# A graph layer, sparse attention and an MLP on one core: W3 and W4 loaded ahead of x, the MLP's first rows turned inside the drain, and a block of ones on TensorE at the start

## The chip, the cores and the metric

The kernel runs on one NeuronCore of a Trainium2 chip. The metric is the device time of one execution in microseconds (us); of several runs the median is taken. Engines: PE (TensorE, matrix products and transposes through an identity), DVE (VectorE), ACT (ScalarE), POOL (GpSimd) and SP (SyncE, which here only issues DMAs).

## The reference

The input x has 128 graphs of 64 nodes with 384 features. Cut to what matters:

```python
# graph layer on n = layernorm(x), adj as both masks
att = (n W1' + b1)(n W2' + b2)' / 28
fusion = softmax(mask0(softmax(mask0(att)) * softmax(mask0(6 adj))))
g1 = (fusion n) W3' + b3
g2 = (softmax(mask1(att)) g1) W4' + b4
x1 = x + g1 + g2
# second layer on hid = layernorm(x1)
normed = ln(hid, g1, b1); scores = sigmoid(normed Wr + br)
attn = softmax(q k' / sqrt(32)) v Wo + bo          # used for the 10 lowest scores of 64
mix = (normed + scores * pooled) Wm + bm           # used for the others
h = hid + where(picked, attn, mix)
out = x1 + h + gelu(ln(h, g2, b2) W1f + bf1) W2f + bf2
```

## The kernel before

The 8192 rows are cut into G = 16 groups of 512 rows (T = 4 tiles of 128 rows; the 384 features are C = 3 chunks of 128). A float32 product that has to be exact is written as three products of fp32r parts (`PRODUCTS`: high·high, low·high, high·low); the helper `split` issues 9 matmuls for one output tile. ACT makes a high part by a copy, DVE the low part by a subtraction.

The program has four phases, and each engine has its own copy of them, written out by hand; within an engine the instructions run in the order of the text, and semaphores order the engines against each other.

- `opening` folds the weights. PE computes Wa = W1·W2 (L1786), turns W3 and W4 (`turned`, L1779), makes small bias vectors with products of one column (`by_feature`, L1772), computes W3·W4 (L1805) and a bias row from it (L1809, L1810), and then transposes the first group's normalised rows (`xt`, L1447, which needs `xn`) and computes t = XT·Wa (`queries_t`, L1420, `xt` and `wa` as inputs). ACT and DVE take each product apart (`high`, `low`). `xn` comes from `x_stats` and `x_rows` on DVE with a power on POOL between them. The loads are issued by SP in this order: W1 and W2 in thirds, x of group 0, W3, W4, adj, then the second layer's weights.
- `both(a, b, nxt, far)` works on the graph layer of one group and the attention of the group before it, for all groups in the middle.
- `drain(a, b)` is the end of that: group a = 15 has no next one to overlap with. It has a second set of banks and tiles, `final` (SV and y_last in the rows stand for its `nh`, `kT` and `y`). In it the MLP's weights are split (`w1_high`, `w1_low`, `w2_high`, `w2_low`), and the MLP's first group of rows is loaded (SP), normalised (`normalise`, `scale_rows` into n2, which is named v_sb), turned on PE (`turn`, L301), scaled and split (`turned_high` on ACT, `turned_low` on DVE), and multiplied by the first slices of W1f (`up`, L313).
- the MLP over all groups: for each of FC = 12 slices, `up` (L313), gelu on ACT, `split_hidden` on DVE, and `down` (L455). `UP_AHEAD` is the number of slices of `up` that the drain has done already.

In the drain, the attention of the last group is the chain `picked_queries` (PE) → `queries` (DVE, L1165, writes q_blk) → `attn_logits` (PE, L1588) → `logits` (DVE) → exp (ACT) → `probabilities` (DVE, L1184) → `prob_t` (PE, L1595) → three times `probable_rows` (PE, L1611, each with a copy by ACT into U; called u rows) → `contexts` → `context_rows` → `row_take` (DVE, L1190) → `scatter` → `merge` (DVE, L1196), whose end is `h_ready`.

## Time and profile before

| | |
|---|---|
| median of 3 runs | 1797.98 us (1796.44 to 1798.53) |
| profiled execution, its own time | 1796.08 us |
| its span, first to last instruction | 1794.1 us |
| PE busy | 1762.3 us |
| DVE busy | 1134.9 us |
| mean granted clock of PE | 0.989 |

The span begins with the first instruction and ends with the last. A granted clock of 1.00 is 2.4 GHz, 0.50 is 1.2 GHz. "Busy" says that an engine had an instruction under way, not that it ran at its full rate.

### The profile page before, as it was taken

Reading aid. Unit: us, or ns where it says so; the run is one execution under the profiler, and the core shown is the slowest. Engines: PE = TensorE matmul, PEld = TensorE weight load, DVE = VectorE, ACT = ScalarE, POOL = GpSimd, SP = SyncE. Lnnn points to the kernel's source line nnn. Section 1 sums busy time; section 2 is a strip of 40 time slices with the busy share of each in tenths; the row PEclk is TensorE's granted clock in tenths of the full one; section 3 lists DMA queues with packets and bytes.
Section 4 is the critical chain, followed back from the end, with each engine's and each line's share of the span. In section 5 each row is a group of like instructions: output and inputs, shape, how many; then the busy total and the mean of one; then the engine's idle time right before and its main releaser. Section 6 shows DMA issues by size and latency. Waiting matters only on the chain.

```text
span 1794.1 us, 34282 instructions
## 1 busy us (share of the span) xinstructions
PE 1762.3 (98%) x13365; PEld 1500.9 (84%) x13365; DVE 1134.9 (63%) x2739; ACT 653.8 (36%) x1271; POOL 72.4 (4%) x71
## 2 busy tenths in 40 slices
PE   7999999999999999999988999999999999999999
PEld 5788878788787788787766999999999999999998
DVE  3787878878788787787775544544444444444543
ACT  2555454454544454444543222212222222222221
POOL 3000000000000000000000000000000000000000
PEclk8999999999999999999998999999999999999999
DMA  5101111111111111111312011111110111111010
GB/s 150 60 19 39 57 49 44 36 45 48 56 38 47 43 38 56 38 56 36 124 54 71 19 46 43 53 53 53 53 50 20 35 53 53 53 53 53 31 40 18
DMA packets 66839, 88.84 MB, mean 50 GB/s; under 512 B 12066, under 2 KB 66340, under 8 KB 66788
## 3 DMA queue, kind: packets, MB, share of 16 engines
q1 hardware_dynamic: 64880, 87.63, 14.5%
q0 software_dynamic: 560, 0.29, 0.1%
q8 instruction: 36, 0.59, 0.1%
q10 hardware_dynamic: 1348, 0.21, 0.1%
q14 instruction: 15, 0.12, 0.0%
HBM read 50.37 MB, written 37.75 MB: 49 GB/s over the span
## 4 chain that ended last, share of the span: by engine, by line
PE 92%; ACT 5%; DVE 1%; issue 1%; DMA 1%; SPq 0%; POOL 0%; ACTq 0%; DVEq 0%
PE bank L1420 27%; PE bank L313 22%; PE bank L455 22%; PE bank L1611 3%; PE bank L1515 2%; PE bank L1640 2%; PE bank L1577 2%; PE bank L1588 2%; PE bank L1472 1%; ACT xt_f L656 1%; PE bank L1622 1%; PE bank L301 1%; ACT xt L655 1%; PE bank L1528 1%; ACT kT L728 1%
## 5 line engine op out<-in xcount | busy, mean ns | idle before, releaser
L455 PE MATMUL bank<-w2s,hid 128*128 128x384 f32 x2304 | 437.1, 337 | 2.1 <-issue 2.1
L455 PEld LDWEIGHTS bank<-w2s,hid 128*128 128x128 f32 x2304 | 404.5, 188 | 16.0 <-issue 2.7
L391 ACT ACTIVATE kT<-bank,hb 128x512 f32<-128x512 f32 x192 | 132.2, 689 | 631.0 <-PE bank L313 631.0
L326 DVE CAST hid<-kT 128x512 fp32r<-128x512 f32 x192 | 82.1, 428 | 416.2 <-ACT kT L391 416.2
L313 PE MATMUL bank<-nht,w1s 128*128 128x512 f32 x864 | 216.3, 395 | 0.0
L313 PEld LDWEIGHTS bank<-nht,w1s 128*128 128x128 f32 x864 | 160.6, 188 | 30.5 <-issue 0.6
L313 PE MATMUL bank<-wk,w1s 128*128 128x512 f32 x576 | 149.5, 394 | 0.0
L328 DVE TENSOR_TENSOR hid<-kT,hid 128x512 fp32r<-128x512 f32 x192 | 133.0, 693 | 6.6
L313 PEld LDWEIGHTS bank<-wk,w1s 128*128 128x128 f32 x576 | 106.6, 187 | 17.5
L1420 PE MATMUL bank<-w3t,xt 128*128 128x384 f32 x576 | 116.6, 347 | 0.0
L1420 PEld LDWEIGHTS bank<-w3t,xt 128*128 128x128 f32 x576 | 98.1, 188 | 18.3 <-issue 16.5
L1420 PE MATMUL bank<-w43t,xt 128*128 128x386 f32 x576 | 112.8, 345 | 0.0
L1420 PE MATMUL bank<-nht,wk 128*128 128x512 f32 x432 | 111.2, 401 | 0.0
L1420 PE MATMUL bank<-xt,wa 128*128 128x512 f32 x432 | 107.3, 399 | 2.6 <-ACT xt_f L656 2.6
L1420 PE MATMUL bank<-wmr,nht 128*128 128x386 f32 x576 | 105.2, 339 | 0.0
L1420 PEld LDWEIGHTS bank<-wmr,nht 128*128 128x128 f32 x576 | 101.8, 188 | 0.5
L1420 PEld LDWEIGHTS bank<-w43t,xt 128*128 128x128 f32 x576 | 99.3, 188 | 3.4
L1420 PEld LDWEIGHTS bank<-xt,wa 128*128 128x128 f32 x432 | 78.9, 188 | 20.0 <-issue 2.8
L1420 PEld LDWEIGHTS bank<-nht,wk 128*128 128x128 f32 x432 | 78.5, 188 | 16.3 <-issue 0.6
L313 PE MATMUL bank<-wmr,w1s 128*128 128x512 f32 x288 | 82.8, 396 | 0.0
L663 ACT ACTIVATE v_sb<-bank,cols 128x512 f32<-128x512 f32 x48 | 33.1, 690 | 126.9 <-PE bank L1420 126.9
L313 PEld LDWEIGHTS bank<-wmr,w1s 128*128 128x128 f32 x288 | 54.0, 187 | 13.1
(280 smaller groups left out, 2371.5 us busy)
## 6 DMA issues: line engine op xcount, KB each, us to landing
x_in<-in_x SPq DMA_DIRECT2D x16, 768.0 KB, 4.7
x_scratch<-x SPq DMA_DIRECT2D x16, 768.0 KB, 3.5
hid<-h_scratch SPq DMA_DIRECT2D x16, 768.0 KB, 4.6
x<-x_scratch SPq DMA_DIRECT2D x16, 768.0 KB, 6.2
...
```

What stands on the lines that cost most here:

```text
L313: mm = nc.tensor.matmul(bank[4 + m % 2][:, :], W1S[a][:, c, m * P:(m + 1) * P], NT2B[odd][b][c], start=(c == 0 and i == 0), stop=(c == C - ...
L326: nc.vector.tensor_copy(HID[0][:, m % R3, :], hid_f[:, m % R3, :]).then_inc(mlp["h_hi"], 1)
L328: nc.vector.tensor_tensor(HID[1][:, m % R3, :], hid_f[:, m % R3, :], HID[0][:, m % R3, :], ALU.subtract)\
L391: nc.scalar.activation(hid_f[:, m % R3, :], bank[4 + m % 2][:, :], ACT.Gelu, bias=hb[:, m:m + 1]).then_inc(mlp["gelu_done"], 1)
L455: mm = nc.tensor.matmul(bank[t][:, 0:D], HID[a][:, k % R3, ts], W2S[b][:, k, :], start=(k == 0 and i == 0), stop=(k == FC - 1 and i == 2))
L663: nc.scalar.activation(t_f[:, m, :], bank[T_BANK[m]][:, :], ACT.Identity, bias=cT[:, m:m + 1]).then_inc(q["t_taken"], 1)
L1420: mm = nc.tensor.matmul(out, lhs[a][c], rhs[b][c], start=(c == 0 and i == 0), stop=(c == C - 1 and i == 2))
L1515: mm = nc.tensor.matmul(bank[X1_BANK[t]][parts(i), 0:D], TNF[:, t, i * L:(i + 1) * L], SV[:, t, i, :], start=True, stop=True)
L1577: mm = nc.tensor.matmul(w.bank[Q_BANK][:, m * GB * K:(m + 1) * GB * K], WQ[:, c, tile(m)], selT[:, c, :, 0:PICKS], start=(c == 0), stop=(c ...
L1588: mm = nc.tensor.matmul(w.bank[LG_BANK][f * S:f * S + HQ * K, b * L:(b + 1) * L], q_blk[:, b, of:of + HQ * K], w.kT[:, at:at + L], start=( ...
L1611: mm = nc.tensor.matmul(w.bank[U_BANK[2 * c + i]][:, t * H * K:(t + 1) * H * K], w.nh[r, t, tile(c)], pT[r, t, :, 0:HQ * K], start=True, s ...
L1640: mm = nc.tensor.matmul(w.bank[POOL_BANK][t * S:t * S + PICKS, 0:D], ctxT[:, c, t * PICKS:(t + 1) * PICKS], WO[:, c, :], start=False, stop ...
```

## The change

It has two parts that don't touch each other.

In the opening, SP issues W3 and W4 ahead of x; the constants' load gets a semaphore of its own; PE first multiplies a block of ones 18 times into a bank that is not read; W3 is turned right behind Wa; x's transposes stand ahead of W3·W4, which goes to other banks (4 to 6); DVE makes x's statistics behind the low parts of Wa and W3; and the clearing of `scat`, `pool_w` and `q_blk` goes from POOL to DVE.

In the drain, the first group's h is loaded into `res` (named nh) instead of `h_in` (named hid), behind the last u rows of b; `normalise` and `scale_rows` stand around the merge of b; the turn and `up` 0 stand around the last group's logits, `up` 1 ahead of its contexts, and a third slice, `up` 2, at its end (UP_AHEAD = 3); the low parts of W2f's slices are made in one go behind the probabilities; and `mixed(a, (2,))` goes ahead of `prob_t(b)`.

```diff
-        W2_AHEAD, UP_AHEAD = 6, 2
+        W2_AHEAD, UP_AHEAD = 6, 3
+        def rows_in(g):
+            return res if isinstance(g, int) and g == 0 else h_in
...
@@ SP opening @@
+                        chunked(gnn_raw["w3"], gW3, "w3_loaded")
+                        chunked(gnn_raw["w4"], gW4, "w4_loaded")
                         sp.dma_start(x_in[:, :, :], x_g[0]).then_inc(q["x_loaded"], 16)
-                        chunked(gnn_raw["w3"], gW3, "w34_loaded")
-                        chunked(gnn_raw["w4"], gW4, "w34_loaded")
...
@@ SP drain @@
-                        sp.wait_ge(q["y_ready"], G * T)
+                        sp.wait_ge(q["u_rows_mm"], 3 * (b + 1))
+                        sp.wait_ge(h_stored, 16 * (G - 2))
+                        sp.dma_start(res[:, :, :], h_g[0]).then_inc(mlp["h_loaded"], 16)
+                        sp.wait_ge(q["hid_ready"], G)
                         sp.wait_ge(q["x1_stored"], 16 * G)
-                        sp.wait_ge(h_stored, 16 * (G - 2))
-                        sp.dma_start(h_in[:, :, :], h_g[0]).then_inc(mlp["h_loaded"], 16)
...
@@ ACT drain @@
+                        act.wait_ge(mlp["small_loaded"], MLP_SMALL)
+                        for c in range(C):
+                            turned_high(act, 0, 0, c)
                         exp_logits(a, final)
+                        w2_high(act, 3)
                         pt_take(a, final)
                         for c in range(C):
                             u_rows_take(a, c, final)
-                        act.wait_ge(mlp["small_loaded"], MLP_SMALL)
-                        for c in range(C):
-                            turned_high(act, 0, 0, c)
                         ctx_take(a, final)
-                        w2_high(act, 3)
...
@@ DVE, ahead of all @@
+                    nc.vector.memset(scat[:, :, :], 0.0)
+                    nc.vector.memset(pool_w[:, :, :], 0.0)
+                    nc.vector.memset(q_blk[:, :, :], 0.0).then_inc(q["ones_set"], 1)
...
@@ PE opening @@
+                        pe.wait_ge(q["ones_set"], 2)
+                        for i in range(18):
+                            nc.tensor.matmul(bank[7][:, 0:P], ones, ones, start=True, stop=True)
```

The first place is PE's opening. The rows are PE's instructions in program order with their shapes: `raw_w` are the raw weights, `cst` the identity, `kT` holds the ones. Before:

```order
L1786 MATMUL bank<-raw_w 128x384 x9
L1772 MATMUL bank<-cols,raw_w 128x1 x9
L1779 MATMUL bank<-cst,raw_w 128x128 x9
L1772 MATMUL bank<-cols,raw_w 128x1 x9
L1779 MATMUL bank<-cst,raw_w 128x128 x9
L1798 MATMUL bank<-cols,b_bc 128x1 x3
L1805 MATMUL bank<-w4t,raw_w 128x384 x9
L1809 MATMUL bank<-w4t,b_bc 128x384 x3
L1810 MATMUL bank<-gnn_rows,kT 128x384
L1447 MATMUL bank<-cst,xn 128x128 x12
L1420 MATMUL bank<-xt,wa 128x512 x27
```

and with the change:

```order
L1785 MATMUL bank<-kT 128x128 x18
L1789 MATMUL bank<-raw_w 128x384 x9
L1779 MATMUL bank<-cst,raw_w 128x128 x9
L1772 MATMUL bank<-cols,raw_w 128x1 x9
L1779 MATMUL bank<-cst,raw_w 128x128 x9
L1772 MATMUL bank<-cols,raw_w 128x1 x9
L1803 MATMUL bank<-cols,b_bc 128x1 x3
L1447 MATMUL bank<-cst,xn 128x128 x12
L1812 MATMUL bank<-w4t,raw_w 128x384 x9
L1817 MATMUL bank<-w4t,b_bc 128x384 x3
L1818 MATMUL bank<-gnn_rows,kT 128x384
L1420 MATMUL bank<-xt,wa 128x512 x27
```

The 18 products of ones stand first (L1785), one turning of a weight (L1779) has moved ahead of the first one-column products, and x's transposes (L1447) ahead of W3·W4 (L1805, now L1812).

The second place is PE's end of the drain, from the last group's queries' logits on. Before:

```order
L1577 MATMUL bank<-selT,wq 128x80 x9
L1588 MATMUL bank<-SV,q_blk 30x64 x48
L1595 MATMUL bank<-cst,SV 128x128 x4
L1611 MATMUL bank<-pT,SV 128x120 x24
L301 MATMUL bank<-cst,v_sb 128x128 x12
L1622 MATMUL bank<-U,wv 32x80 x36
L313 MATMUL bank<-nht,w1s 128x512 x9
L1640 MATMUL bank<-wo,ctxT 20x384 x12
L313 MATMUL bank<-nht,w1s 128x512 x9
L1648 MATMUL bank<-SV,scatT 128x384 x4
L455 MATMUL bank<-w2s,hid 128x384 x12
```

and with the change (`up` is L319 now, `down` L461, the turn L307):

```order
L1577 MATMUL bank<-selT,wq 128x80 x9
L307 MATMUL bank<-cst,v_sb 128x128 x12
L1588 MATMUL bank<-SV,q_blk 30x64 x48
L319 MATMUL bank<-nht,w1s 128x512 x9
L1595 MATMUL bank<-cst,SV 128x128 x4
L1611 MATMUL bank<-pT,SV 128x120 x24
L319 MATMUL bank<-nht,w1s 128x512 x9
L1622 MATMUL bank<-U,wv 32x80 x36
L1640 MATMUL bank<-wo,ctxT 20x384 x12
L1648 MATMUL bank<-SV,scatT 128x384 x4
L319 MATMUL bank<-nht,w1s 128x512 x9
L461 MATMUL bank<-w2s,hid 128x384 x24
```

The turn of n2 has moved from behind the u rows to the front, and the products L313 (now L319) are spread ahead of, between and behind the attention's steps; two `down` now follow each other.

The third place is DVE in the same stretch, whose steps release those of PE. Before, from `w2_low` 0 behind `unrouted`:

```order
L347 TENSOR_TENSOR w2s<-w_raw,w2s 128x384
L1165 TENSOR_TENSOR q_blk<-bank,cols 32x8x3x10 x4
L1196 TENSOR_TENSOR y_sb<-bank,y_sb 128x384 x4
L1175 TENSOR_REDUCE small<-bank 128x8
L1176 TENSOR_TENSOR SV<-bank,small 128x512
L1182 TENSOR_REDUCE small<-SV 128x8
L1183 RECIPROCAL small<-small 128x8
L1184 TENSOR_TENSOR SV<-SV,small 128x512
L234 BN_STATS stats<-hid 128x6 x4
L237 COPY singles<-stats 128x1
L239 BN_AGGR mv<-stats 128x2 x4
L242 TENSOR_SCALAR small<-mv 128x4
```

and with the change, from the statistics behind `row_take` of b:

```order
L1193 TENSOR_TENSOR kT<-bank,r_bias 128x384
L237 BN_STATS stats<-nh 128x6 x4
L240 COPY singles<-stats 128x1
L242 BN_AGGR mv<-stats 128x2 x4
L245 TENSOR_SCALAR small<-mv 128x4
L1199 TENSOR_TENSOR y_sb<-bank,y_sb 128x384 x4
L253 TENSOR_SCALAR v_sb<-nh,mv,small 128x384 x4
L1168 TENSOR_TENSOR q_blk<-bank,cols 32x8x3x10 x4
L1157 SCALAR_TENSOR_TENSOR y_last<-y_last,small,hid 128x384 x4
L1178 TENSOR_REDUCE small<-bank 128x8
L1179 TENSOR_TENSOR SV<-bank,small 128x512
L298 TENSOR_TENSOR nht<-kT,nht 128x512 x3
```

The statistics of the MLP's first rows (L234, now L237) and their scaling (L250, which stood further down than these rows go, now L253) have moved ahead of `queries` (L1165, now L1168), with b's merge between them; `turned_low` (L298) now stands between the logits and the probabilities.

## Rows read from the trace of the kernel before

**Rows 1.** The page: busy time, share of the span and instructions of each engine
```profile
PE 1762.3 (98%) x13365; PEld 1500.9 (84%) x13365; DVE 1134.9 (63%) x2739; ACT 653.8 (36%) x1271; POOL 72.4 (4%) x71
```

**Rows 2.** Windows, PE alone: stretch, its length, busy us, instructions, granted clock
```profile
977.23:1794.00 816.77, 813.83 (x4162) 1.00 0.13 45
```

**Rows 3.** Waits of PE, whole span: us in total, times, longest us
```profile
PE bank L1786 <- DMA raw_w<-in_L_gnn_W: 5.2, 2, 5.0
PE bank L1595 <- DVE SV L1184: 3.9, 1, 3.9
...
PE bank L455 <- issue: 2.1, 1, 2.1
```

**Rows 4.** Chain of waits, opening: start us, us, what
```profile
5.70 12.80 DMA raw_w<-in_L_gnn_W
...
27.80 7.98 PE bank L1805 x18
...
42.72 12.77 PE bank L1420 x63
```

**Rows 5.** Timeline of the opening: start us, us, engine, line, instructions
```profile
4.99 4.21 PE L1786 MATMUL bank<-raw_w 128*128 128x384 f32 x6 [4.99 <-DMA raw_w<-in_L_gnn_W]
...
9.41 5.01 PE L1786 MATMUL bank<-raw_w 128*128 128x384 f32 x12 [0.21 <-DMA raw_w<-in_L_gnn_W]
...
15.02 1.93 DVE L952 BATCH_NORM_STATS2 stats<-x_in 128x6 f32<-128x384 f32 x4
...
18.86 1.65 DVE L971 TENSOR_SCALAR xn<-x_in,mv,small 128x384 f32<-128x384 f32 x4 [1.23 <-POOL small L620]
...
37.63 0.91 PE L1810 MATMUL bank<-gnn_rows,kT 2*128 2x384 f32 x2
...
38.62 1.53 PE L1447 MATMUL bank<-cst,xn 128*128 128x128 f32 x12
```

**Rows 6.** Windows of the opening: busy us of the engines, granted clock
```profile
19.00:27.80 8.80, 8.45 (x42) 8.39 (x41) 4.62 (x12) 2.49 (x6) 0.00 (x0) 0.50 0.67 244
27.80:31.00 3.20, 3.20 (x5) 1.80 (x6) 0.00 (x0) 0.00 (x0) 0.00 (x0) 0.50 0.02 5
```

**Rows 7.** Timeline of the drain, up to 934 us
```profile
907.48 1.99 PE L1588 MATMUL bank<-kT,q_blk 128*30 128x64 f32 x96 [0.45 <-DVE q_blk L1165]
...
916.39 1.16 PE L1611 MATMUL bank<-pT,nh 64*128 64x120 f32 x16
...
932.33 0.56 DVE L1190 TENSOR_TENSOR kT<-bank,r_bias 128x384 f32<-128x384 f32 x1 [3.57 <-PE bank L1640]
```

**Rows 8.** Timeline of the drain from 934 us
```profile
935.96 0.37 SPq L596 DMA_DIRECT2D hid<-h_scratch  x1
...
937.90 1.66 DVE L1165 TENSOR_TENSOR q_blk<-bank,cols 32x240 f32<-32x240 f32 x4 [1.51 <-PE bank L1577]
939.59 1.95 DVE L1196 TENSOR_TENSOR y_sb<-bank,y_sb 128x384 f32<-128x384 f32 x4
...
939.70 3.55 PE L1588 MATMUL bank<-SV,q_blk 128*30 128x64 f32 x96 [1.84 <-DVE q_blk L1165]
...
946.99 1.93 DVE L234 BATCH_NORM_STATS2 stats<-hid 128x6 f32<-128x384 f32 x4
...
949.01 2.06 PE L1611 MATMUL bank<-pT,SV 64*128 64x120 f32 x16 [0.77 <-ACT pT L746]
...
951.03 1.65 DVE L250 TENSOR_SCALAR v_sb<-hid,mv,small 128x384 f32<-128x384 f32 x4 [0.50 <-POOL small L257]
...
961.17 2.37 PE L313 MATMUL bank<-nht,w1s 128*128 128x512 f32 x9
...
970.90 2.32 PE L455 MATMUL bank<-w2s,hid 128*128 128x384 f32 x12 [2.14 <-issue]
...
977.23 2.25 PE L313 MATMUL bank<-nht,w1s 128*128 128x512 f32 x9
```

**Rows 9.** Windows of the drain: granted clock
```profile
947.50:959.50 12.00, 9.85 (x64) 8.01 (x62) 6.39 (x20) 5.46 (x10) 1.25 (x1) 0.50 0.00 1
```

More of the change, by code:

```diff
@@ L276, in mlp_groups, with affine @@
             group(G - 1, 1, False, True)
-        W2_AHEAD, UP_AHEAD = 6, 2
+        W2_AHEAD, UP_AHEAD = 6, 3
+        def affine(g):
+            return hid_f if isinstance(g, int) and g == 0 else y_f
         def turned_high(act, g, odd, c):
@@ L611, in _ @@
                         pool.dma_start(dst, src, allow_slow_non_contiguous=True).then_inc(mlp["small_loaded"], 16)
-                    nc.gpsimd.memset(scat[:, :, :], 0.0)
-                    nc.gpsimd.memset(pool_w[:, :, :], 0.0)
-                    nc.gpsimd.memset(q_blk[:, :, :], 0.0).then_inc(q["zeroed_pool"], 1)
                     def rstd(g):
@@ L1268, in drain @@
                         row_take(b)
+                        normalise(dve, 0)
+                        merge(b)
+                        scale_rows(dve, 0)
+                        queries(a, final)
                         unrouted(a, final)
-                        w2_low(dve, 0)
-                        queries(a, final)
-                        merge(b)
                         logits(a, final)
-                        probabilities(a, final)
-                        normalise(dve, 0)
-                        for m in range(1, 3):
-                            w2_low(dve, m)
-                        scale_rows(dve, 0)
-                        for m in range(3, W2_AHEAD):
-                            w2_low(dve, m)
                         for c in range(C):
                             turned_low(dve, 0, 0, c)
+                        probabilities(a, final)
+                        for m in range(W2_AHEAD):
+                            w2_low(dve, m)
                         row_take(a, final)
@@ L1362, in opening @@
                         shared_column()
-                        low(W43T, "w43_hi", "w43_lo", 0)
+                        for part in W43T:
+                            ins = nc.vector.memset(part[:, :, D + 1:WM].bitcast(F32), 0.0)
+                        ins.then_inc(q["u_step"], 1)
+                        x_stats(0)
+                        x_rows(0)
                         dve.wait_ge(q["c_mm"], 1)
@@ L1366, in opening @@
                         nc.vector.tensor_copy(beta[:, :], v[:, 4:5]).then_inc(q["c_taken"], 1)
-                        dve.wait_ge(q["gb_mm"], 1)
-                        nc.vector.tensor_copy(g_bias[:, :], bank[5][:, 0:D]).then_inc(q["gb_taken"], 1)
-                        for part in W43T:
-                            ins = nc.vector.memset(part[:, :, D + 1:WM].bitcast(F32), 0.0)
-                        ins.then_inc(q["u_step"], 1)
                         xt_lo(0)
                         xt_lo_wrap(0)
+                        low(W43T, "w43_hi", "w43_lo", 4)
+                        dve.wait_ge(q["gb_mm"], 1)
+                        nc.vector.tensor_copy(g_bias[:, :], bank[7][:, 0:D]).then_inc(q["gb_taken"], 1)
                         dve.wait_ge(q["gb_taken"], 1)
@@ L1734, in drain @@
                         attn_logits(b)
[L1735 removed]
+                        mixed(a, (0, 1, 2), final)
                         prob_t(b)
[L1737 removed]
                         probable_rows(b, 0)
@@ L1753, in drain @@
                         picked_queries(a, final)
+                        pe.wait_ge(h_ready, b * T + T)
+                        for c in range(C):
+                            turn(pe, 0, c)
                         attn_logits(a, final)
+                        up(pe, 0, 0, 0, True)
                         prob_t(a, final)
@@ L1757, in drain @@
                             probable_rows(a, c, final)
-                        pe.wait_ge(h_ready, b * T + T)
-                        for c in range(C):
-                            turn(pe, 0, c)
+                        up(pe, 0, 0, 1, True)
                         contexts(a, final)
-                        up(pe, 0, 0, 0, True)
                         context_rows(a, final)
-                        up(pe, 0, 0, 1, True)
                         scatter(a, final)
+                        up(pe, 0, 0, 2, True)
                     v = bank[7]
@@ L1788, in opening @@
                         mm.then_inc(q["wa_mm"], 1)
+                        pe.wait_ge(q["cst_loaded"], 16)
+                        pe.wait_ge(q["w3_loaded"], 16)
+                        turned("w3", 3).then_inc(q["w3_mm"], 1)
                         pe.wait_ge(q["gnn_small_loaded"], GNN_SMALL)
```

52 lines of the change are left out of this document (24 added, 28 removed).

## The prediction

> **What bounds the kernel now.** I read the page first. PE is busy for 1762.3 of 1794.1 us of span, DVE for 1134.9 [rows 1]: a PE-bound kernel with some 32 us of PE idle. Then the windows, to see where that idle lies. From 977.23 to the end PE is busy 813.83 of 816.77 us at full clock [rows 2], so the MLP's steady part has nothing to give, and the change does not touch it; the loop over the groups is the same code. What is left is the two places that the change touches, the opening and the drain. The waits of PE say the same: 5.2 us for the first weights, 3.9 for the last probabilities, 2.1 ahead of the first down-projection (L455) [rows 3]. The last is put down to "issue", but `down` at k = 0 also asks for `h_ready` of the last group, and DVE's merge ends right there.
>
> Busy is not the same as fast. The windows of the opening show a granted clock of 0.50, the lower level of 1.2 GHz, from 19 to 31 us [rows 6], while PE ran transposes, 128x1 products and the first passes of W3·W4. The drain has it too: 0.50 from 947.5 to 959.5 [rows 9]. And the first window of Wa = W1·W2 shows a busy PE whose first 6 passes took 4.21 us and whose next 12 took 5.01 [rows 5]: 0.70 us a pass, then 0.42 over a mix, so it began at the lower level whatever the column says.
>
> So in both places the end is set by a chain: in the opening the landing of W3/W4 at 18.50, W3·W4 (7.98 us), its split, then x's transposes and t = XT·Wa at 42.72 [rows 4]; in the drain the last group's attention, then the turn of the MLP's first rows, then `up`, each behind the other.
>
> **The change, opening.** (a) The block of ones: 18 products of 128x128, two passes each, 36 passes. At 1.2 GHz a 384-wide pass costs about 0.64 (the 4.21 us hold 6 passes [rows 5] and a small end), so a 128-wide one 0.21 and the block 7.7 us from its start near 1.6 to 9.3; if the clock rises after the first 3 to 6 us of it, as it did 6.4 us into Wa, the end is at 7 to 8.6. W1, W2's first parts land at 4.98, so the block is longer than the wait it fills: Wa starts 2 to 4 us later, but at 0.32 a pass needs 5.8 us instead of 9.4. It ends between 13.3 and 15.1; before, 14.42 [rows 5]. That is −1.1 to +0.7 and I take 0, for (b) shows that it isn't on the path.
> (b) W3 and W4 now load ahead of x, so x takes the last place in the same queue and the same bytes stand before it: it lands about where W4 did, 18.5. DVE is ready at 19 anyway (Wa's low part and W3's come first). The Trainium skill (DMA: Bandwidth & Descriptors, Queues, rings and completion order) says that each engine of the DMA consumes a ring's descriptors in order, which agrees with the landings here, as W4 issued last of the three landed last. From stats to normalised rows takes 5.5 us before (15.02 to 18.86 + 1.65 [rows 5]), so xn is ready at 24.6. W3 and W4 are turned by then.
> (c) PE then does x's 12 transposes ahead of W3·W4: 1.53 us at full clock [rows 5], up to twice at the low one; I take 2.8, as PE has just run the kind of work that held 0.50 [rows 6]. To 27.4.
> (d) W3·W4 still costs 7.98, its first 4 us at 0.50: to 35.4. The bias rows follow, from the product's end at 35.78 to 38.54 [rows 4, 5], 2.8 us: to 38.2. ACT's copies of XT and DVE's low part lie under (d).
> (e) t starts at 38.2 instead of 42.72: **4.5 us**. W3·W4's split (ACT 1.2, DVE 1.5 us), which PE waited for, now lies under t's 6.4 us. It is done at 38.2 too, and the next product only wants it when t ends, so there are 6 us of slack. The masks and the load of the next x hang on g_bias and move with it. Bounds: all at full clock, 24.6 + 1.5 + 6.0 + 2.8 = 34.9, 7.8 gained; x landing 2 us later, 2.5 gained.
> (f) The clearing of scat, pool_w and q_blk goes from POOL to DVE, some 2 us before anything it waits for has landed: nothing.
>
> **The change, drain.** (g) mixed(a, 2) ahead of prob_t(b) fills 1.4 us of wait but takes away what covered ACT's copy of the transposed probabilities: 0.3 is left. (h) h of group 0 is loaded into `res`, no longer behind the y rows at 935.96 [rows 8] but after the last u rows of b, near 924: there by 930, when DVE gets to it. (i) DVE: row_take ends at 932.9 − 0.3 [rows 7]. Stats to variance takes 2.6, the merge of b 1.95 with POOL's power under it, the scaling 1.65 [rows 8]: n2 at 938.9. That is not free: `queries` stood at 937.90 [rows 8] and now ends at 940.6, 1.0 later. (j) PE: the 12 transposes fit between 939 and 941 (at the low clock, 942), then attn_logits, 1.99 us at full clock [rows 7] and 3.55 as it ran before [rows 8]. Then DVE's two steps, then the three turned_low, 2.1 us, ahead of the probabilities, while PE runs `up` 0 behind them. The u rows, at 949.01 before [rows 8], start at 950 with a full clock and at 952.6 without, so 1.0 to 3.6 later. (k) What is then no longer behind them: the turn 3.1, `up` 0 2.3 (from 2.37 [rows 8]), the wait of 2.1 [rows 3], 7.5 in all. Newly bare are ACT's copy of the contexts 0.5, since `up` 0 covered it, and row_take 0.65, since `up` 1 did: 6.35 left. (l) A u block is 1.16 us at full clock [rows 7] and 2.06 now [rows 8]: 2.7 more if the three run fast. If not, `up` 1 starts slow, 0.9 less.
> Sum: all low 6.35 − 3.6 − 0.9 = 1.9, all at full clock 6.35 − 0.9 + 2.7 = 8.2. Before, attn_logits ran at the low clock, after a stretch in which PE was short of work [rows 8], and this stretch stays; but the gap behind the logits was 3.9 us [rows 3] and will be under 2, with `up` 0 behind it. So I take logits slow and the u rows half fast: 6.35 − 3.0 + 1.2 = **4.5 us**. `up` 2, moved ahead of the first `down`, lies under the merge; PE should reach `up` 3 (977.23 before [rows 8]) 4.5 us sooner.
>
> Sum: 4.5 + 4.5 = 9.0. The profiled execution took 1796.08 for its span of 1794.1; the median of the runs is 1797.98, 1.9 above. So 1787.1 by the one, 1789.0 by the other.
>
> **Where page and row differ.** The Trainium skill (TensorE: Matmul & The Clock Gate, Part 4: PE-mode transpose) says that transposes don't count as a busy PE and so never raise the clock. Here the window at 0.50 ends at 959.5 [rows 9], right behind u rows and 3.1 us of transposes, with no dense product since, which rather speaks against it. By the rule, (c) and (j) stay at 1.2 GHz.
>
> **Rivals.**
> A. The drain runs low throughout, as the transposes and small products that now stand there together don't raise the clock: 1.9 in place of 4.5, total 6.4, 1791.6. For it: 12 us at 0.50 with PE busy 9.85 [rows 9]. Against: `up` 0, 9 dense products, now stands in its middle. The transpose rule above would favour it. Chance 0.25.
> B. The clock stays up in both: 7.8 + 8.2 = 16 at most; more likely only one of them, 5 us more: 1784. For it: the block of ones lifts it early. Against: PE still runs 128x1 products from about 15 to 24, the work that went with 0.50 [rows 6]. Chance 0.12.
> C. The block changes nothing and x is the bound: x lands near 21 as the queues share with later weights, xn at 26.5, opening 2.5, total 7: 1791. Chance 0.13.
> D. Slower: the block of ones doesn't lift the clock. It ends at 9.3, Wa's 18 passes at 0.64 take 11.5, to 20.8, and everything behind it, Wa's split and so the stats on DVE (in order), is 6.4 late; W3·W4 runs wholly low, 11.5 for 7.98. That is 9.9 lost. Against it stand the 4.5 of the opening and, since such a clock would also hold in the drain, the 1.9 of A: 3.5 slower, 1801.5. It decides when Wa ends later than about 20. Before, the clock rose 6.4 us into dense passes, so I give 0.03.
> E. The drain gives nothing: all low (1.9 left), and `up` 0 is 2 us late on top since the split of its input queues behind the logits on DVE, with the probabilities behind both. Only the opening's 4.5 is gained, 1793.5. For it: DVE is in order and takes 2.1 us for the three. Against: ACT has its parts ready by then. Chance 0.07.
>
> **Numbers.** The forecast has 0.40: **1789.0**, its own range 1787 to 1791. 0.2% is 3.6 us, about what a measurement tells from no change. A, C and B are all over it, E a little. Range 1785 to 1793.5: leaves out half of B, D and half of E. Faster 0.91, same 0.06, slower 0.03.
>
> **What would show it.** PE's first product of t (XT·Wa) at 38 and not 42.7; W3·W4 starting near 27.5; stats of x at 19. In the drain: transposes of n2 at 939, u rows at 951 to 952 (4.5 less of each if the opening gave its part), the first `down` with no wait ahead of it, and `up` 3 near 968 where it was 977.23. Wrong if: Wa ends after 16; the x stats wait for a DMA past 20; PE waits over 3 us between logits and `up` 0; u blocks 2.06 all three.

## The result: 1779.4 us, twice the gain that was forecast

| | before | after |
|---|---|---|
| median of 4 runs | 1797.21 us (1794.65 to 1798.53) | 1779.36 us (1778.11 to 1783.65) |
| profiled execution, its own time | 1796.08 us | 1778.11 us |
| its span | 1794.1 us | 1776.3 us |
| mean granted clock of PE | 0.989 | 0.997 |

The ratio is 0.991, with a 95% interval of 0.9893 to 0.9927: 17.8 us less, where 9.0 were forecast. It is below the range's lower end of 1785.

PE's line on the page of the changed kernel, against [rows 1]:

```profile
PE 1753.3 (99%) x13401; PEld 1496.4 (84%) x13401; DVE 1133.7 (64%) x2742; ACT 653.8 (37%) x1271; POOL 70.3 (4%) x68
```

PE is busy for 9.0 us less, though it runs 36 passes more, those of the ones (6.55 us). No other product was added or taken away, so the same products took 15.5 us less: most of what was gained is speed, not idle time. The windows, PE alone, show a stretch behind the opening and the MLP's steady part (length, busy us, instructions, granted clock, then DMA):

```profile
50.00:100.00 50.00, 48.37 (x323) 0.97 0.11 35
959.43:1776.00 816.57, 813.83 (x4162) 1.00 0.13 45
```

The MLP's steady part has the 813.83 busy us of [rows 2], to the digit. All of the 17.8 us lies ahead of `up` 3, which starts at 959.43 and not at 977.23. Two positions cut it into the places: t = XT·Wa starts at 35.36 (42.72 before [rows 4]), 7.36 sooner; the logits of group b at 899.18 (907.48 before [rows 7]), 8.30 sooner; `up` 3, 17.80 sooner. So the opening gave **7.4** (4.5 forecast), the stretch behind it **0.9** (nothing forecast), the drain **9.5** (4.5 forecast). The drain's part is firm, the first two less so: a second profile of the same program (e9 below) has t at 36.34 and the logits of b at 900.87, which is 6.4, 0.2 and 9.5 us.

**The opening.** The timeline of the changed kernel, first PE, then DVE (start us, us, engine, line, instructions, and in brackets the idle time ahead and what ended it), against [rows 5]:

```profile
1.57 6.55 PE L1785 MATMUL bank<-kT 128*128 128x128 f32 x36 [1.57 <-DVE kT L932]
7.95 5.97 PE L1789 MATMUL bank<-raw_w 128*128 128x384 f32 x18
...
23.95 2.79 PE L1447 MATMUL bank<-cst,xn 128*128 128x128 f32 x12 [2.90 <-DVE xn L974]
26.54 6.12 PE L1812 MATMUL bank<-w4t,raw_w 128*128 128x384 f32 x18
...
35.36 6.46 PE L1420 MATMUL bank<-xt,wa 128*128 128x512 f32 x27
```

```profile
18.32 0.55 DVE L955 BATCH_NORM_STATS2 stats<-x_in 128x6 f32<-128x384 f32 x1
...
22.16 1.65 DVE L974 TENSOR_SCALAR xn<-x_in,mv,small 128x384 f32<-128x384 f32 x4 [1.23 <-POOL small L622]
```

The ones take 6.55 us and end at 8.1, so Wa starts 3.0 us later than before but runs its 18 passes in 5.97 us (9.43 before), and ends at 13.9 (14.42 before). x's statistics start at 18.3, the normalised rows are there at 23.8, and PE waits 2.90 us for them. W3·W4 takes 6.12 us where it took 7.98 [rows 4].

The windows show the clock that goes with it (length, busy us of PE, PEld, DVE, ACT and POOL, granted clock):

```profile
13.90:20.40 6.50, 6.44 (x59) 6.39 (x57) 5.09 (x16) 3.64 (x9) 0.00 (x0) 0.97 1.11 285
20.50:26.50 6.00, 3.10 (x15) 3.04 (x16) 2.42 (x12) 1.42 (x3) 1.04 (x1) 0.50 0.72 264
27.00:35.36 8.36, 8.36 (x27) 4.48 (x25) 3.07 (x6) 2.60 (x7) 0.00 (x0) 1.00 0.00 0
925.00:955.00 30.00, 21.98 (x321) 15.99 (x313) 19.41 (x46) 14.31 (x26) 1.01 (x1) 1.00 0.08 28
```

The clock stays up through most of the one-column products, falls at 20 in the last of them, and is back by 27.00, less than 0.5 us into W3·W4. Before, it was at 0.50 from 19 to 31 [rows 6] (18.0 to 31.7 in finer windows), and W3·W4 was 3.9 us old when it rose.

**The drain.** The timeline, against [rows 7] and [rows 8]:

```profile
929.94 1.07 PE L307 MATMUL bank<-cst,v_sb 128*128 128x128 f32 x8 [1.11 <-DVE v_sb L253]
931.50 0.66 PE L307 MATMUL bank<-cst,v_sb 128*128 128x128 f32 x4 [0.49 <-ACT kT L291]
932.08 1.99 PE L1588 MATMUL bank<-SV,q_blk 128*30 128x64 f32 x96
936.19 2.37 PE L319 MATMUL bank<-nht,w1s 128*128 128x512 f32 x9 [2.12 <-DVE nht L298]
938.96 0.66 PE L1595 MATMUL bank<-cst,SV 128*128 128x128 f32 x4 [0.40 <-DVE SV L1187]
940.38 1.16 PE L1611 MATMUL bank<-pT,SV 64*128 64x120 f32 x16 [0.77 <-ACT pT L748]
...
944.00 1.16 PE L1611 MATMUL bank<-pT,SV 64*128 64x120 f32 x16 [0.66 <-ACT U L761]
945.08 2.36 PE L319 MATMUL bank<-nht,w1s 128*128 128x512 f32 x9
...
949.30 2.13 PE L1640 MATMUL bank<-wo,ctxT 128*20 128x384 f32 x24 [0.48 <-ACT ctxT L765]
952.12 0.93 PE L1648 MATMUL bank<-SV,scatT 32*128 32x384 f32 x8 [0.68 <-DVE SV L1193]
...
955.18 4.41 PE L461 MATMUL bank<-w2s,hid 128*128 128x384 f32 x24
```

The logits take 1.99 us (3.55 before), each u block 1.16 (2.06), and the last window above has the whole stretch at 1.00, where [rows 9] had 12 us at 0.50. PE's gap ahead of the probabilities' transposes (L1595) has shrunk from 3.87 to 0.40, but a new wait of 2.12 stands ahead of `up` 0, for its split input. DVE's rows between the logits and the probabilities:

```profile
934.84 0.69 DVE L1179 TENSOR_TENSOR SV<-bank,small 128x512 f32<-128x512 f32 x1
935.45 1.89 DVE L298 TENSOR_TENSOR nht<-kT,nht 128x512 fp32r<-128x512 f32 x3
937.25 0.68 DVE L1185 TENSOR_REDUCE small<-SV 128x8 f32<-128x512 f32 x1
```

The three low parts (L298) start while ACT still works on the exponentials, so from the subtraction (L1179) to the sum (L1185) it is 2.41 us where it was 1.39: they cost the chain 1.0, not 2.1. The waits of PE, in us, times, longest, against [rows 3]:

```profile
PE bank L1447 <- DVE xn L974: 2.9, 1, 2.9
PE bank L319 <- DVE nht L298: 2.1, 1, 2.1
...
PE bank L1595 <- DVE SV L1187: 0.4, 1, 0.4
```

The 2.1 us of "issue" ahead of the first `down` are gone. The two new ones at the top, 2.9 and 2.1, are both on DVE.

### The profile page after: what moved, and what is told of

It reads as the page before. It is cut to its first block, busy times and chain, and to the rows that moved or that the text cites. A ratio compares the mean times of both kernels' runs of the same rounds, so it can differ in the third digit from the quotient of the medians.

```text
span 1776.3 us, 34355 instructions
## 1 busy us (share of the span) xinstructions
PE 1753.3 (99%) x13401; PEld 1496.4 (84%) x13401; DVE 1133.7 (64%) x2742; ACT 653.8 (37%) x1271; POOL 70.3 (4%) x68
## 4 chain that ended last, share of the span: by engine, by line
PE 93%; ACT 4%; DVE 2%; issue 1%; POOL 0%; DVEq 0%; ACTq 0%; POOLq 0%
PE bank L1420 28%; PE bank L461 23%; PE bank L319 23%; PE bank L1611 3%; PE bank L1515 2%; PE bank L1640 2%; PE bank L1588 2%; PE bank L1577 2%; PE bank L1472 1%; PE bank L1622 1%; ACT xt_f L658 1%; PE bank L307 1%; PE bank L1528 1%; ACT xt L657 1%; ACT kT L730 1%; PE bank L1648 1%
## 5 line engine op out<-in xcount | busy, mean ns | idle before, releaser
L461 PE MATMUL bank<-w2s,hid 128*128 128x384 f32 x2304 | 436.9, 337 | 0.0
L461 PEld LDWEIGHTS bank<-w2s,hid 128*128 128x128 f32 x2304 | 404.5, 188 | 13.4 <-issue 0.2
L319 PE MATMUL bank<-nht,w1s 128*128 128x512 f32 x864 | 216.4, 395 | 2.1 <-DVE nht L298 2.1
L319 PEld LDWEIGHTS bank<-nht,w1s 128*128 128x128 f32 x864 | 160.6, 188 | 32.6 <-DVE nht L298 2.3
L319 PE MATMUL bank<-wk,w1s 128*128 128x512 f32 x576 | 149.5, 394 | 0.0
L319 PEld LDWEIGHTS bank<-wk,w1s 128*128 128x128 f32 x576 | 106.6, 187 | 17.5
L1420 PEld LDWEIGHTS bank<-w3t,xt 128*128 128x128 f32 x576 | 98.1, 188 | 18.3 <-issue 16.5
L1420 PEld LDWEIGHTS bank<-xt,wa 128*128 128x128 f32 x432 | 78.9, 188 | 17.8 <-issue 0.5
L319 PE MATMUL bank<-wmr,w1s 128*128 128x512 f32 x288 | 82.8, 396 | 0.0
L319 PEld LDWEIGHTS bank<-wmr,w1s 128*128 128x128 f32 x288 | 54.0, 187 | 13.1
```

Source lines behind the costliest of these rows:

```text
L319: mm = nc.tensor.matmul(bank[4 + m % 2][:, :], W1S[a][:, c, m * P:(m + 1) * P], NT2B[odd][b][c], start=(c == 0 and i == 0), stop=(c == C - ...
L461: mm = nc.tensor.matmul(bank[t][:, 0:D], HID[a][:, k % R3, ts], W2S[b][:, k, :], start=(k == 0 and i == 0), stop=(k == FC - 1 and i == 2))
L1420: mm = nc.tensor.matmul(out, lhs[a][c], rhs[b][c], start=(c == 0 and i == 0), stop=(c == C - 1 and i == 2))
```

## The experiments

I added up, for the profile of each kernel, the time at a granted clock of 0.50 in the three places where there is any: up to 50 us, 50 to 100 us, and the drain. The column doesn't show the low level at the very start: it reads 1.00 over the first 6 passes of Wa in the kernel before, which took 0.70 us each [rows 5] where a pass of Wa takes 0.33 in the changed kernel.

| kernel | time, ratio to the kernel before (95%) | t starts | drain, logits b to `up` 3 | low clock, us |
|---|---|---|---|---|
| before | 1797 | 42.72 | 69.75 | 13.7, 6.8, 17.1 |
| after | 1779.36, 0.991 | 35.36 | 60.25 | 6.8, 3.4, 0 |
| e1 opening only | 1789.19, 0.9959 (0.9946 to 0.9973) | 35.93 | 69.83 | 10.2, 3.4, 17.1 |
| e2 drain only | 1786.37, 0.9941 (0.9928 to 0.9955) | 43.04 | 60.24 | 17.1, 6.8, 0 |
| e3 no ones | 1780.64, 0.9913 (0.9898 to 0.9928) | 36.44 | 60.23 | 10.2, 6.8, 0 |
| e4 before, with ones | 1795.61, 0.9992 (0.9983 to 1.0001) | 41.86 | 69.66 | 13.7, 6.8, 17.1 |
| e5 before, drain filled | 1794.27, 0.9986 (0.9977 to 0.9995) | 44.12 | 66.36 | 20.5, 3.4, 3.4 |
| e6 W3·W4 first | 1779.63, 0.9903 (0.989 to 0.9917) | 32.49 | 62.72 | 3.4, 3.4, 6.8 |
| e7 `up` 0 late | 1787.12, 0.9942 (0.9928 to 0.9955) | 36.05 | 68.07 | 10.2, 6.8, 17.1 |
| e8 x first | 1784.92, 0.9939 (0.9925 to 0.9953) | 39.63 | 62.79 | 13.7, 3.4, 6.8 |
| e9 after, again | 1781.11, 0.9915 (0.9901 to 0.9928) | 36.34 | 60.27 | 10.2, 6.8, 0 |
| e10 after, drain filled | 1780.31, 0.9904 (0.9888 to 0.9919) | 36.22 | 62.92 | 10.2, 3.4, 6.8 |
| e11 low parts early | 1776.47, 0.9894 (0.9879 to 0.991) | 32.51 | 60.82 | 3.4, 3.4, 3.4 |
| e12 e11, filled | 1777.37, 0.9897 (0.9882 to 0.9912) | 32.94 | 59.31 | 6.8, 3.4, 0 |

e1 to e4, e5 to e8 and e9 to e12 ran together, each set beside the kernel before (1797.07, 1796.44 and 1797.64). The positions are those of one profiled execution.

**The two parts apart.** e1 is the kernel before with the opening's part of the diff, e2 with the drain's.

> The kernel before with the opening's part of the change alone, block of ones included; its drain is that of before. Theory 1 (the two parts are independent, and what I mis-sized in each is the clock): the opening gives the 8.3 us by which the last groups' logits (L1588) start sooner in the profile after, 8 us in the time, and the drain still shows a granted clock of 0.50 from the turn's region on for about 12 us. Theory 2 (the block of ones or the earlier start shifts the clock's state in the drain too): 12 us or more, with the drain's u blocks at 1.16 us in place of 2.06. My forecast for this part was 4.5.

> The kernel before with the drain's part alone; its opening is that of before. Theory 1: 9.5 us, the distance that the profile after shows between the last groups' logits and up 3, with a granted clock of 1.00 all through the drain and u blocks at 1.16 us, because dense products now stand between the attention's steps. Theory 2 (the full clock in the drain came from the opening's part): 2 to 5 us, with 0.50 over the u blocks.

e1 measured 7.9 us faster, e2 10.7; the sum, 18.6, is the whole within what is measured. Each moved only its own place: e1's drain is 69.83, e2's t is at 43.04. So the two parts gain separately, and both were under-sized.

**The ones.** e3 is the changed kernel without them, e4 the kernel before with them.

```diff
-                        pe.wait_ge(q["ones_set"], 2)
-                        for i in range(18):
-                            nc.tensor.matmul(bank[7][:, 0:P], ones, ones, start=True, stop=True)
```

> The changed kernel without the 18 products of ones. Theory 1a (the block is worth what Wa runs faster, but x's landing and DVE's order hide it): within 1 us of the changed kernel. Theory 1b (the block moves the moment at which the clock falls past the one-column products): W3's and W4's turning and the one-column products take twice as long again (2.1 and 3.9 us), W3.W4 starts later and slow, and the time is 3 to 4 us above the changed kernel. The reading of the two profiles (clock 1.00 until 20.4 us after, 0.50 from 19 us before) favours 1a, as Wa ended only 0.5 us sooner.

> The kernel before with nothing but the 18 products of ones ahead of Wa. The landing of W3 and W4 at 18.5 us still sets the chain, so a faster Wa is hidden: within 1 us of the kernel before. If the block shifts where the clock falls, the stretch from 18.5 to 31 us at 0.50 gets shorter or longer, worth up to 3 us either way.

e3 is 1.3 us over the first measurement of the changed kernel and 0.5 under the second (e9); its t starts at 36.44, that of e9 at 36.34. e4 is 1.5 us under its kernel before, with no change just inside its interval, and its t starts 0.9 sooner. What the ones give can't be told from nothing; 0 to 1.5 us. And they are not what makes W3·W4 short: it took 6.47 in e3 without them and 6.46 in e9 with them, and 7.66 in e4, the order of before with them.

**What the clock in the drain hangs on.** e7 takes the changed kernel and moves `up` 0 alone, behind the u rows:

```diff
                         attn_logits(a, final)
-                        up(pe, 0, 0, 0, True)
                         prob_t(a, final)
                         for c in range(C):
                             probable_rows(a, c, final)
+                        up(pe, 0, 0, 0, True)
```

> The changed kernel with up 0 of the drain moved from between the last group's logits and prob_t to behind its u blocks. Theory 1 (up 0 there holds the clock): PE stands idle 4.8 us, the clock falls to 0.50, the u blocks take 2.06 again; 2.3 us for up 0, now bare, and 3 for the clock, minus the 0.4 of the shorter wait: 5 us above the changed kernel. Theory 2 (the clock holds for other reasons): up 0 alone, 2 us above.

Its timeline of PE, and the windows of all engines:

```profile
934.13 3.10 PE L1588 MATMUL bank<-SV,q_blk 128*30 128x64 f32 x96
942.12 1.11 PE L1595 MATMUL bank<-cst,SV 128*128 128x128 f32 x4 [4.89 <-DVE SV L1187]
944.00 2.07 PE L1611 MATMUL bank<-pT,SV 64*128 64x120 f32 x16 [0.77 <-ACT pT L748]
...
951.44 5.42 PE L319 MATMUL bank<-nht,w1s 128*128 128x512 f32 x18
```

```profile
933.20:936.20 3.00, 3.00 (x68) 2.67 (x70) 1.99 (x4) 2.94 (x5) 0.00 (x0) 0.50 0.00 0
936.90:939.90 3.00, 0.33 (x15) 0.17 (x6) 2.58 (x5) 1.17 (x3) 0.00 (x0) 1.00 0.00 0
940.00:952.80 12.80, 8.61 (x55) 7.26 (x56) 4.81 (x10) 4.25 (x9) 0.00 (x0) 0.50 0.00 1
```

Everything else of the drain's order is there, and it took 68.07, 1.7 less than before. Against the changed kernel's profile its drain is 7.8 us longer. But 1.1 of these are the logits, 3.10 for 1.99, and they stand **ahead** of the block that was moved, so its place can't have slowed them. The fair neighbour is e8 (below), which has the changed kernel's drain and whose logits ran low as well:

```profile
936.70 3.21 PE L1588 MATMUL bank<-SV,q_blk 128*30 128x64 f32 x96
942.04 3.64 PE L319 MATMUL bank<-nht,w1s 128*128 128x512 f32 x9 [2.12 <-DVE nht L298]
947.18 1.16 PE L1611 MATMUL bank<-pT,SV 64*128 64x120 f32 x16 [0.77 <-ACT pT L748]
```

In e8 the clock fell once more, 0.7 us into `up` 0, but was back 0.5 us behind its end, and all three u blocks ran at full rate; its drain is 62.79, and e6's, of the same kind, 62.72. Against these two the place of `up` 0 is worth 5.3 us, and in the time it is 5 to 6 (5 by the ratios of e7 and e9, 6 by their medians; all five executions of e7 have a mean clock of 0.990 to 0.993, those of e9 0.993 to 0.995). It fills the wait that stands bare here, 4.89 us ahead of L1595; and with that wait bare the clock is at 0.50 from 940 until 2.1 us into `up` 0 (in the wait itself, with PE at 0.33 of 3 us, the column reads 1.00), and each u block takes 2.07. The probabilities' transposes and the u rows, 7.2 us of busy PE in the 11.4 from 940.0 to 951.4, did not lift it.

e5 asks the reverse: it leaves the order of the kernel before and puts products that nobody reads into its two waits.

```diff
                         picked_queries(a, final)
+                        pe.wait_ge(q["st_taken"], a + 1)
+                        for i in range(8):
+                            nc.tensor.matmul(bank[3][:, 0:P], ident, WO[:, 0, 0:P], start=True, stop=True)
                         attn_logits(a, final)
+                        for i in range(5):
+                            nc.tensor.matmul(bank[3][:, 0:D], ident, WO[:, 0, :], start=True, stop=True)
                         prob_t(a, final)
```

> The kernel before with nothing moved, but with products whose result nobody reads put on PE in the last group's drain: 8 of 128x128 ahead of its logits and 5 of 128x384 between its logits and prob_t, about 1.7 and 3.2 us of work inside waits of 1.8 and 3.9 us. Theory 1 (of the drain's 10 us more than half is the clock, which dense products between the attention's steps keep up): granted clock 1.00 throughout, logits 1.99 for 3.55, u blocks 1.16 for 2.06, turn 1.5 for 3.16, in all 6.5 us sooner than the kernel before, near 1790.5. Theory 2 (the moved order is what gains, and the clock comes along with less idle time): 0 to 1 us either way, clock still 0.50 over the u blocks.

The timeline of PE and the windows of e5; the unread products are L1756 and L1759:

```profile
939.70 1.99 PE L1756 MATMUL bank<-wo,cst 128*128 128x128 f32 x16
941.70 1.99 PE L1588 MATMUL bank<-SV,q_blk 128*30 128x64 f32 x96
943.62 3.49 PE L1759 MATMUL bank<-wo,cst 128*128 128x384 f32 x10
...
967.91 3.21 PE L455 MATMUL bank<-w2s,hid 128*128 128x384 f32 x12 [2.14 <-issue]
970.91 2.98 PE L313 MATMUL bank<-nht,w1s 128*128 128x512 f32 x9
```

```profile
936.00:969.00 33.00, 26.52 (x344) 18.97 (x337) 22.12 (x50) 14.22 (x26) 1.25 (x1) 1.00 0.23 75
969.50:972.00 2.50, 2.50 (x9) 2.31 (x8) 1.98 (x2) 0.00 (x0) 0.00 (x0) 0.50 0.56 206
```

The clock stays at 1.00 over the whole attention. The first `down` starts 58.43 us behind the logits of b (909.48), and before it was 63.42: **5.0 us for the clock alone**, nothing moved. Which of the two blocks keeps the clock up was not tried apart. Then the old wait of 2.14 us, which this kernel keeps, is followed by a low stretch, and 1.6 of the 5.0 are lost again. Its opening was slower than any other (t at 44.12), so its time shows only 2.2 us. The positions are those of one profiled execution, but the mean clock bears them out: 0.991 or 0.992 in all eleven executions, where the fifteen of the kernel before had 0.988 to 0.990.

So of the drain's 9.5 us the clock alone is worth about 5 (e5). The order without `up` 0's place is worth 1.7 in e7. Most of the other 3 is `up` 0 itself, 2.37, which lies in a wait in the changed kernel and bare in e7. That split is an estimate put together from two kernels, and not measured in one.

**The opening's order.** e6 puts W3·W4 back ahead of x's transposes:

```diff
                         pe.wait_ge(q["w4t_taken"], C)
-                        xt(0, first=True)
...
                         mm.then_inc(q["w43_mm"], 1)
+                        xt(0, first=True)
                         pe.wait_ge(q["c_taken"], 2)
```

> The changed kernel with W3.W4 back ahead of x's transposes, and those ahead of the bias rows. In the changed kernel PE waits 2.9 us for xn at 21 us though W3.W4 could run from 19.4 on. Theory 1 (W3.W4 behind the transposes is not what gains; the wait for xn is now the bound): W3.W4 from 19.8 to 26, transposes to 27.5, bias rows to 30.3 under the split of XT, t at 30.3 in place of 35.4: 5 us less than the changed kernel, 1774. Theory 2 (the transposes between keep ACT's and DVE's split hidden, and without them PE waits 2.6 us again as before): 2 us less or nothing.

e6's row of W3·W4 and two windows of its drain:

```profile
20.93 7.54 PE L1811 MATMUL bank<-w4t,raw_w 128*128 128x384 f32 x18
```

```profile
928.70:931.50 2.80, 2.80 (x65) 2.47 (x66) 1.92 (x4) 2.74 (x5) 0.00 (x0) 0.50 0.00 0
935.60:938.40 2.80, 2.80 (x8) 2.05 (x8) 2.73 (x7) 0.40 (x1) 0.00 (x0) 0.50 0.00 0
```

e6 closes the wait of 2.9 for xn, and t starts at 32.49, 2.9 sooner than in the changed kernel, not 5, for W3·W4 begins at 20.93, 0.4 us behind the clock's fall, and takes 7.54. The drain then has two short stretches at 0.50 that the changed kernel's profile doesn't have, with the same code, and is 2.5 longer. The time can't be told from the changed kernel's: 1779.63, where 1774 was expected.

e8 loads x ahead of W3 and W4 again:

```diff
+                        sp.dma_start(x_in[:, :, :], x_g[0]).then_inc(q["x_loaded"], 16)
                         chunked(gnn_raw["w3"], gW3, "w3_loaded")
                         chunked(gnn_raw["w4"], gW4, "w4_loaded")
-                        sp.dma_start(x_in[:, :, :], x_g[0]).then_inc(q["x_loaded"], 16)
```

> The changed kernel with the loads in the order of before, x ahead of W3 and W4. W4 then lands at 18.5 again, x at 13.4. Theory 1 (the opening gains by the order on PE and DVE, and what its title names, the order of the loads, gives little): W4 is turned at 18.5 to 19.7 in place of 16.9, ACT's copy ends at 21, still before xn at 24, so t starts within 1 us of the changed kernel's. Theory 2 (the landing of W4 is still on the path): DVE's and PE's steps behind W4 are late by 1.7 us and t with them, and the clock falls earlier: 2 to 3 us slower.

Its timeline of PE, where it turns W3 and then W4:

```profile
16.50 1.17 PE L1779 MATMUL bank<-cst,raw_w 128*128 128x128 f32 x9 [2.04 <-DMA raw_w<-in_L_gnn_W]
...
21.01 2.16 PE L1779 MATMUL bank<-cst,raw_w 128*128 128x128 f32 x9
```

In e8 PE waits 2.04 us for W3 and turns W4 only at 21.01 (16.87 in the changed kernel); t starts at 39.63. The order of the loads is worth 3.3 us of the opening's gain by e9's start of t and 4.3 by that of the changed kernel's first profile; the time is 3.8 us over e9, of which up to 2.5 can be the drain's low stretches. The theory that the order of the loads hardly matters fell.

**Is there more?** e9 is the changed kernel once more; e10 adds five such unread products ahead of the turn in its drain; e11 is e6 with two of the three low parts of the turned rows ahead of the logits on DVE and `unrouted` behind the probabilities; e12 is e11 with e10's products and, near 58 us, four more ahead of `fn_t(0)`, the first group's next transposes, and three behind it.

```diff
                         queries(a, final)
-                        unrouted(a, final)
+                        turned_low(dve, 0, 0, 0)
+                        turned_low(dve, 0, 0, 1)
                         logits(a, final)
-                        for c in range(C):
-                            turned_low(dve, 0, 0, c)
+                        turned_low(dve, 0, 0, 2)
                         probabilities(a, final)
+                        unrouted(a, final)
```

and what e10 and e12 add, in the drain and (e12 alone) ahead of `fn_t(0)`, with three more behind it:

```diff
                         picked_queries(a, final)
+                        pe.wait_ge(q["st_taken"], a + 1)
+                        for i in range(5):
+                            nc.tensor.matmul(bank[3][:, 0:P], ident, WO[:, 0, 0:P], start=True, stop=True)
                         pe.wait_ge(h_ready, b * T + T)
...
+                        for i in range(4):
+                            nc.tensor.matmul(bank[6][:, 0:P], ident, WO[:, 0, 0:P], start=True, stop=True)
                         fn_t(0)
```

> The changed kernel itself, on the chip and beside the runs of the next three. Its six profiles' relatives show two kinds of drain: 60.2 us from the last groups' logits to up 3 at a granted clock of 1.00, and 62.7 to 62.8 with 4.5 to 6 us at 0.50. Theory 1 (the same program falls into either): its executions spread over some 5 us, and each 0.001 of mean granted clock goes with 1 to 2 us. Theory 2 (each program has its own fixed clock pattern): spread under 1.5 us. Median 1780.

> The changed kernel with 5 products of 128x128 that nobody reads in PE's 1.1 us wait ahead of the turn. Theory 1 (the drain's low clock in some executions comes from the light stretch ahead of the turn): drain 60.2 us at clock 1.00, median 1 to 2 us under the changed kernel and less spread. Theory 2 (the extra products delay the turn, and the clock falls by chance anyway): same median or 0.3 us above.

> W3.W4 first in the opening (as in the run of that name) and, in the drain's DVE order, the first two turned_low ahead of the last group's logits, the third behind them, and unrouted behind the probabilities. PE waited 2.1 us for the turned_low ahead of up 0. Theory 1 (that order is the bound there): the wait shrinks to 0.5 and the probabilities come 1.1 us sooner, so 1.1 us less than the run with W3.W4 first. Theory 2 (the low parts ahead of the logits delay them): no gain. With the opening's 3 us: 1775.5 if the clock holds.

> The run before this one with products that nobody reads in three waits of PE: 5 of 128x128 ahead of the turn in the drain, and 4 and 3 ahead of fn_t(0) and nf(0) in the opening, where each profile shows 3.5 to 7 us at 0.50 some 60 to 70 us in. Theory 1 (dense work in short waits keeps the clock up): no low stretch there, 1.5 to 3 us less than without, near 1773. Theory 2 (too little to matter): same as without.

e9 gave 1781.11 (1779.74 to 1783.51), 1.8 over the first measurement of the same program. Its five executions line up with their own mean clock: the three at 0.995 took 1779.74 to 1781.11, the two at 0.993 took 1782.72 and 1783.51. e10 gains nothing that can be told from e9 (0.8 us by the medians), and its profile is the one case against `up` 0 as the keeper of the clock. `up` 0 stands in its place there, at full rate, and the clock falls 3.4 us behind it all the same: the first u block takes 1.16, the other two 2.07 and 2.06.

```profile
942.95 2.07 PE L1611 MATMUL bank<-pT,SV 64*128 64x120 f32 x16 [0.65 <-ACT U L761]
```

So the block makes the fast chain likely (all three u blocks at 1.16 in the changed kernel, e2, e3, e6, e8, e9, e11 and e12), and not certain. e11 is the fastest, 1776.47 (1775.77 to 1781.58), 4.6 under e9; by the ratios, whose intervals overlap (0.9894 and 0.9915), that is likely and not certain. In its timeline the wait of 2.12 is down to 0.53:

```profile
929.58 3.09 PE L1589 MATMUL bank<-SV,q_blk 128*30 128x64 f32 x96
932.60 1.66 PE L319 MATMUL bank<-nht,w1s 128*128 128x512 f32 x6
934.79 0.96 PE L319 MATMUL bank<-nht,w1s 128*128 128x512 f32 x3 [0.53 <-DVE nht L298]
```

but its logits ran low, 3.09 us. e12's drain, 59.31 and all at full clock, is the shortest of all, yet its time can't be told from e11's; the products near 58 us didn't remove the low stretch of 3.4 us there.

## Why the prediction was wrong

The sign was right and the size was not, by 8.8 us. The step that failed is the level of the clock, in (d), (j) and (l). Step by step:

- (a) The ones: taken 0, and e3, e4 and e9 show 0 to 1.5 us. Wa ended at 13.9, inside the 13.3 to 15.1 given (by (a)'s own 7 and 5.8 the lower end is 12.8). Right as far as it can be told.
- (b) x in last place: statistics forecast at 19, seen at 18.3; xn at 24.6, seen at 23.8. Right, 0.8 sooner (e9: 19.0 and 24.5).
- (c) The transposes took 2.79; I took 2.8. Right.
- (d) "W3·W4 still costs 7.98, its first 4 us at 0.50" **failed**. From its start to t it was 8.82 us, forecast 10.8. The clock rose at its very start. (b) and (d) together are the missing 2.8 us of the opening.
- (e) Right in that t follows the bias row directly. But the wait was read wrongly. Before, PE didn't wait for W3·W4's split: DVE ended it at 38.57, with the bias row (38.54). It waited for the copies of XT:

```profile
37.08 1.49 DVE L1306 TENSOR_TENSOR w43t<-bank,w43t 128x384 fp32r<-128x384 f32 x3 [13.29 <-ACT w43t L873]
42.72 6.43 PE L1420 MATMUL bank<-xt,wa 128*128 128x512 f32 x27 [2.56 <-ACT xt_f L656]
```

This 2.56 us is gone, as the copies lie under W3·W4; its split ends at 35.5, behind the bias rows. The sum goes by positions and isn't touched by it.
- (f) Right: nothing waits for the clearing. It did one thing that (f) doesn't name: DVE's six instructions of L1292 (now L1293) took 4.01 us before, one of them 3.17, while POOL issued its last loads and cleared `q_blk` (12.45 to 14.17), and 1.82 with the clearing on DVE. No run shows whether that is worth anything.
- Nothing was forecast for the stretch behind the opening. It gave 0.94, with the clock at 0.97 over 50 to 100 us where the kernel before had 0.93, and PE just as busy. In e9, the same program, the clock there was 0.93 and the stretch gave 0.23: most of the 0.94 is luck of the one execution.
- (g) and (h) Forecast 0.3; the last `row_take` of b stood 0.74 us nearer to b's logits. h was there when DVE got to it.
- (i) The rows n2 were ready 30.6 us behind b's logits, forecast 31.4. Right.
- (j) The u rows, "1.0 to 3.6 later" and taken at 3.0, came 0.3 us **sooner** against b's logits. **Failed**: 2.0 of the 3.3 are clock (logits 1.99 for 3.55, the probabilities' transposes 0.66 for 1.12), 1.1 is the turned low parts, which I had priced at 2.1 and which cost 1.0, as half of them lay under the exponentials; the few tenths left are the start of the logits (32.9 us behind b's, forecast 33.5 at full clock).
- (k) Forecast 6.35 no longer behind the u rows; measured from the start of what follows the u rows to `up` 3 it is 14.35 for 20.78: 6.43. The waits named as newly bare are there (0.48 and 0.68). Right.
- (l) "Half fast", 1.2, **failed**: all three ran fast, 2.7.

The drain's missing 5.0 us are thus (j) with 3.3 and (l) with 1.5; 3.5 of the 5.0 are one term, the clock, and with the 2.0 of W3·W4 and the 0.9 behind the opening it makes 6.4 of the 8.8 missed, by this one profile. The order and the counts held within a microsecond at each step but that of the low parts. My sums for both levels were there too: 7.8 for the opening (7.4 seen) and 8.2 for the drain (9.5 seen; by (j)'s own delay of 1.0 the sum is 8.05, and half of 2.7 is 1.35, not 1.2). What failed is which level I took. I held that the work that went with 0.50 before would go with it again. Rival B, the clock up in both places, came nearest; it had 0.12. In the drain it is what happened; in the opening the clock did fall, at 20, for 6.8 us instead of 13.7. Its "at most 16" was still under the 17.8 measured, and its "5 us more" for one place alone is not what its sums give, 3.3 or 3.7.

e7, set beside e6 and e8, shows what decided most of it in the drain: the place of one block of nine products. I had seen that block and its place, and counted it as work that fills a wait, not as what keeps the later products at full rate. e5 shows the clock's share with nothing moved. That e7's 1.7 us is near rival A's 1.9 says little: A had `up` 0 in its place and the whole drain low, and e7 has `up` 0 bare, 2.3 us, and its contexts at full rate. As forecast, with `up` 0 in place, A did not happen in any profile.

For the opening, what lifted the clock so early is shown only by association. W3·W4 took 6.12 to 7.15 us in the seven profiles in which it stands right behind x's transposes (after, e1, e3, e7 to e10), and 7.54 to 8.66 in the seven in which it stands behind one-column products (before, e2, e4, e5, e6, e11, e12; in e6 and e11 the clock was up until 0.4 us ahead of it). In the changed kernel's profile the transposes themselves ran at 0.50 for 2.6 us before the clock was back. The Trainium skill (TensorE: Matmul & The Clock Gate, Part 4: PE-mode transpose) says that transposes don't count as a busy PE in the same way, and that full speed doesn't engage for them. The trace rather speaks against it: between the fall at 20.0 and the rise at 26.8 PE ran 1.1 us of one-column products, stood idle for 2.9, ran 2.6 of transposes and 0.3 of W3·W4. A kernel with other work of the same length in their place was not tried.

Why the same drain code falls into 60.2 in some profiles (after, e2, e3, e9) and into 62.7 to 62.9 in others (e6, e8, e10) stays open. The low stretches in those three differ, nothing else in their drains' order does but e10's five products; what sets them off was not found.

Of the other rivals, C (x lands at 21) did not happen: x's statistics began at 18.3. D would have had Wa end after 20 (13.9). E's late `up` 0 did happen, as a wait of 2.12, but the low parts cost the probabilities 1.0 and not 2.1.

## What to carry to other kernels

Price a stretch of small products and waits at both levels of the clock, and treat the level as a term with its own place and chance: in this drain it was worth about 5 of 9.5 us. In a latency chain at the end of a pipeline, put a block of dense products that has to be done anyway into the longest gap between the small ones; it can pay twice, by the gap it fills and by the chain behind it, which ran fast in eight profiles of nine (not in e10). Dense here means products like those of `up` (128x512) or the unread ones of e5 (128x128 and 128x384), not transposes, one-column products or u rows. When two executions of one program differ by a few us, look at their mean clock before looking for a cause in the code.

## What the runs showed of the chip

- A one-column product (128x1) is no cheap one: 18 passes took 2.07 us at full clock (changed kernel) and 3.84 at the low one (e8); nine transposes of 128x128 took 1.17 and 2.16.
- The clock stayed at 0.50 with PE busy 8.45 of 8.80 us with one-column products and transposes [rows 6], and 7.2 of 11.4 with u rows and the turned probabilities (e7). In e5 the same u rows ran at 1.00 when dense products stood ahead of them.
- One wait, both outcomes: in e5 the 2.14 us ahead of the first `down` were followed by a fall to 0.50, 1.2 us into the dense products behind it, and in the kernel before by none. The 2.12 us ahead of `up` 0 were followed by a fall 0.6 us into it in e6, and by none in the changed kernel.
- The changed program's nine executions spread over 5.5 us, nearly a third of what the whole change gave, and in the order of their mean clock: 1778.1 and 1778.2 at 0.997, 1779.7 to 1781.1 at 0.995, 1782.7 to 1783.7 at 0.993. The positions of a single profile are to be read with that in mind.
